# Query projection of the second attention in two-byte halves, split by GpSimd

## The diff under test

The normalised queries `QN` of a batch are split on GpSimd into a float16 copy and the float16 remainder (`QHL`), and the weight is split once in the same way (`WQ`, in the place of an integer weight of the second feed-forward that has been turned by then). TensorE turns both halves (eight float16 transposes instead of four float32 ones), ScalarE copies both, and the projection is three products of halves (high by high, weight low by query high, weight high by query low). VectorE's next use of `QN` waits for the split, and TensorE's turn waits for it too.

```diff
-        QTr = by_slot(H[:, :, :].rearrange("p t d -> p (t d)")[:, 2560:3584], DC)
+        QHL = H[:, :, :].rearrange("p t d -> p (t d)")[:, 3584:4096].bitcast(F16).rearrange("p (z c d) -> p z c d", z=2, c=QT)
+        QTr = H[:, :, :].rearrange("p t d -> p (t d)")[:, 2560:3584].bitcast(F16).rearrange("p (s n) -> p s n", s=2)
+        WQ = AT[:, 1].rearrange("p c d -> p (c d)").bitcast(F16).rearrange("p (z n) -> p z n", z=2)
...
+            def split_weights():
+
+                pool.wait_ge(s_("w1_ps"), 2)
+                w = AT[:, 0].rearrange("p c d -> p (c d)")
+                pc.step(pool.tensor_copy(WQ[:, 0], w))
+                pc.step(pool.tensor_tensor(WQ[:, 1], w, WQ[:, 0], ALU.subtract))
+
+            def split_query(b):
+
+                pool.wait_ge(s_("qn_ready"), b + 1)
+                if b >= 1:
+                    pool.wait_ge(s_("qt_ps"), b)
+                pc.step(pool.tensor_copy(QHL[:, 0], QN[:, b % 2]))
+                pool.tensor_tensor(QHL[:, 1], QN[:, b % 2], QHL[:, 0], ALU.subtract).then_inc(s_("q_split"), 1)
+
+            split_weights()
             rsqrt_batch("q", 0, 0)
+            split_query(0)
             rsqrt_batch("q", 1, 1)
+            split_query(1)
...
             for b in range(2, 5):
                 rsqrt_batch("q", b, b % 2)
+                split_query(b)
             pool.wait_ge(s_("values_clear"), 2)
             for b in range(3):
                 rsqrt_batch("q", 5 + b, (5 + b) % 2)
+                split_query(5 + b)
                 v_slot(b, b)
...
             def query_norm(b):
                 if b >= 2:
-                    dve.wait_ge(s_("qt_ps"), b - 1)
+                    dve.wait_ge(s_("q_split"), b - 1)
...
                 act.wait_ge(s_("qt_ps"), b + 1)
-                cp(QTr[:, b % 2].rearrange("p c d -> p (c d)"), bank(4 + b % 2)).then_inc(s_("qt_sb"), 1)
+                if b >= 2:
+                    act.wait_ge(s_("q_ps"), b - 1)
+                cp(QTr[:, b % 2], bank16(4 + b % 2)).then_inc(s_("qt_sb"), 1)
...
             def turn_query(b):
 
-                pe.wait_ge(s_("qn_ready"), b + 1)
-                four_transposes(bank(4 + b % 2), QN[:, b % 2]).then_inc(s_("qt_ps"), 1)
+                pe.wait_ge(s_("q_split"), b + 1)
+                to = bank16(4 + b % 2)
+                for z in range(2):
+                    for q in range(QT):
+                        for c in range(DC):
+                            at = z * 2 * D + c * S + q * P
+                            last = pe.transpose(to[:, at:at + P], QHL[:, z, q, c * P:c * P + P], ident16[:, :])
+                last.then_inc(s_("qt_ps"), 1)
...
                 for g in range(DC):
-                    for c in range(DC):
-                        last = mm(bank(7 - b % 2)[:, g * S:g * S + S], AT[:, 0, c, g * P:g * P + P], QTr[:, b % 2, c], start=(c == 0), stop=(c == DC - 1))
+                    n = 0
+                    for wz, xz in ((0, 0), (1, 0), (0, 1)):
+                        for c in range(DC):
+                            last = mm(bank(7 - b % 2)[:, g * S:g * S + S], WQ[:, wz, c * D + g * P:c * D + g * P + P],
+                                      QTr[:, b % 2, xz * 2 * D + c * S:xz * 2 * D + c * S + S], start=(n == 0), stop=(n == 5))
+                            n += 1
```

## What the kernel has to compute

```
x = x + tanh(g_xattn[0]) * L0_xattn(layernorm(x), ctx, ctx, mask)
x = x + tanh(g_ffn[0])   * L0_ffn(layernorm(x), w_gate, w_up, w_down)      # 4-bit weights, 16-bit activations
x = x + tanh(g_xattn[1]) * L1_xattn(layernorm(x), ctx, ctx, Wq, bq, Wk, bk, Wv, bv, Wo, bo)
x = x + tanh(g_ffn[1])   * L1_ffn(layernorm(x), clip_x, clip_d, w_gate, w_up, w_down)   # 8-bit

def L1_xattn(q, k, v, ...):            # 16 heads of 16
    Q = heads(q @ Wq.T + bq); K = heads(k @ Wk.T + bk); V = heads(v @ Wv.T + bv)
    return (softmax(Q @ K.T) @ V) @ Wo.T + bo
```

## Where the time went without the edit

| | before |
|---|---|
| median of 3 runs | 469.55 us |
| the profiled execution's own time | 467.4 us |
| its span | 465.5 us |
| TensorE busy | 408.7 us (88%) |
| VectorE busy | 365.1 us (78%) |
| ScalarE busy | 327.6 us (70%) |
| GpSimd busy | 139.3 us (30%) |
| mean granted TensorE clock | 0.98 |
| chain that ended last | PE 57%, DVE 25%, ACT 9%, issue 5%, POOL 2% |

### Profiler output for the unedited kernel

One profiled execution on the slowest core, in us unless ns is written; L12 is line 12 of the kernel. 1 busy time (PEld: TensorE's weight loads), 2 busy tenths in 40 slices (PEclk: granted clock), 3 DMA queues, 4 the chain that ended last, 5 costly groups with the idle time before them and its releaser, 6 DMA issues.

```text
span 465.5 us, 7799 instructions
## 1 busy us (share of the span) xinstructions
PE 408.7 (88%) x2737; PEld 256.5 (55%) x2737; DVE 365.1 (78%) x754; ACT 327.6 (70%) x470; POOL 139.3 (30%) x120
## 2 busy tenths in 40 slices
PE   2999899789999929988899888999999998869974
PEld 2889688545544404456788653545655554533343
DVE  2779957756877997997878876788898883477997
ACT  4747488686658886878577568787777778429970
POOL 3111199530006777540211104300110100005626
PEclk9999999999999968989999989999999999999999
DMA  8930100603100000000044212122022000000005
GB/s 260 347 117 0 46 0 2 180 29 128 33 3 0 0 0 1 0 1 0 1 131 131 58 39 67 34 68 69 7 63 68 1 0 1 1 0 0 2 0 182
DMA packets 35072, 24.09 MB, mean 52 GB/s; under 512 B 3552, under 2 KB 34400, under 8 KB 34912
## 3 DMA queue, kind: packets, MB, share of 16 engines
q1 hardware_dynamic: 34464, 23.67, 16.7%
q10 hardware_dynamic: 576, 0.00, 0.1%
HBM read 17.37 MB, written 6.29 MB: 51 GB/s over the span
## 4 chain that ended last, share of the span: by engine, by line
PE 57%; DVE 25%; ACT 9%; issue 5%; POOL 2%; DMA 1%; DVEq 0%; SPq 0%; ACTq 0%; POOLq 0%
PE PS L1472 15%; PE PS L1617 7%; PE PS L1570 5%; PE PS L1547 5%; PE PS L1605 4%; DVE GU L801 4%; PE PS L1563 3%; PE PS L1335 3%; PE PS L1381 3%; PE PS L1363 2%; PE PS L1638 2%; DVE gmx L955 2%; PE PS L1395 1%; PE PS L1402 1%; DVE GU L948 1%
## 5 line engine op out<-in xcount | busy, mean ns | idle before, releaser
L801 DVE TENSOR_REDUCE GU<-PS 128x2 f32<-128x512 f32 x128 | 82.2, 681 | 18.0 <-PE PS L1570 16.6
L1472 PE MATMUL PS<-KQ,W 128*128 128x512 f16 x396 | 89.6, 386 | 4.4 <-ACT GU L1174 3.8
L1258 ACT ACTIVATE GU<-PS 128x512 f32<-128x512 f32 x128 | 73.5, 598 | 26.5 <-PE PS L1605 24.8
L1472 PEld LDWEIGHTS PS<-KQ,W 128*128 128x128 f16 x396 | 38.8, 99 | 51.0 <-ACT GU L1174 4.1
L371 POOL TENSOR_TENSOR brstd<-bvare,half 128x2 f32<-128x2 f32 x16 | 11.9, 746 | 160.4 <-DVE bvare L872 105.4
L1010 ACT ACTIVATE GU<-PS 128x512 f32<-128x512 f32 (+1 forms) x64 | 40.0, 657 | 22.0 <-PE PS L1472 11.6
L1570 PE MATMUL PS<-GU 96*128 96x512 f16 x128 | 45.8, 384 | 9.4 <-DVE GU L801 5.7
L1605 PE MATMUL PS<-GU 128*128 128x256 f16 x256 | 48.3, 273 | 1.8 <-ACT GU L1258 1.5
L432 POOL TENSOR_TENSOR GU<-GU 128x1024 int32<-128x1024 int32 x12 | 28.1, 2357 | 32.2 <-DVE GU L706 32.2
L1605 PEld LDWEIGHTS PS<-GU 128*128 128x128 f16 x256 | 22.6, 98 | 21.8 <-ACT GU L1258 7.5
L1547 PE MATMUL PS<-W,GU 128*128 128x256 f16 x288 | 33.1, 272 | 1.4 <-issue 1.4
(11 more groups left out here) (211 smaller groups left out, 861.3 us busy)
## 6 DMA issues: line engine op xcount, KB each, us to landing
GU<-k_scratch SPq DMA_DIRECT2D x48, 64.0 KB, 2.4
GU<-q_scratch SPq DMA_DIRECT2D x24, 128.0 KB, 2.6
k_scratch<-KQ SPq DMA_DIRECT2D x4, 512.0 KB, 5.4
q_scratch<-KQ SPq DMA_DIRECT2D x32, 64.0 KB, 1.7
out<-H SPq DMA_DIRECT2D x16, 128.0 KB, 1.8
GU<-in_ctx SPq DMA_DIRECT2D x4, 256.0 KB, 3.5
GU<-in_mask_BxS_ik SPq DMA_DIRECT2D x1, 1024.0 KB, 7.5
ui<-in_ctx SPq DMA_DIRECT2D x4, 256.0 KB, 5.9
```

The source lines that it names most:

```text
L801: dve.tensor_reduce(NMX[:, c, 2 * u:2 * u + 2], bank(at + c).rearrange("p (e k) -> p e k", e=2), AX.X, ALU.max, negate=True).then_inc(s_(" ...
L1258: act.activation(PT[:, u, e].rearrange("p c q -> p (c q)"), bank(2 + e), ACT.Exp).then_inc(s_("pt_ready"), 1)
L1472: last = mm(out_, W0[:, n, wz, d * 768 + j * P:d * 768 + j * P + P], XT[xz][:, d, TW * c:TW * c + TW], start=(e == 0 and d == 0), stop=(e ...
```

## Timing with the edit

New time over old: 1.0065, so slower.

The changed kernel takes 472.0 us, the median of 20 runs (466.21 to 473.67); the kernel before, beside it, 469.64 us (465.92 to 470.53). The ratio is 1.0065, 95% interval 1.0038 to 1.0091: slower by 0.65%, inside the one per cent that was forecast, and the time lies inside the range.

The account below looks back on a forecast made before the run. TensorE was taken to bound the down-product stage once under way, others only its start. 1.9 + 1.2 - 3.4 = -0.3, plus about half a microsecond for stretched steps and 0.8 for the clock, gave 470.5 us, range 467 to 474.

Parts of the forecast that it names:

- The first wait: Before TensorE turns the first queries: two added GpSimd steps, about 0.55 and 1.1 us, with starts 1.9, wholly on the path: +1.9.
- The half microsecond that was added for steps stretched by VectorE's traffic: On GpSimd's split steps: VectorE's traffic stretches them, adding about half a microsecond to the time.
- The clock: After TensorE's wait before the first turn, 3.7 us: clock falls, costing 1.5 to 2 us, about as likely as not; 0.8 added.
- The third turn: Third queries, normalised 1.16 us before they are turned, with the delayed residual ahead of them: a stall of about 1.2 us.
- From the fourth batch on the split hides.: From the fourth queries on, the maxima lengthen TensorE's period, so GpSimd's split hides; no cost entered.
- The savings: Query projections: twelve two-byte matmuls for eight float32 records, 1.31 instead of 1.73 us, 0.42 less per batch.
- the equal cost of the transposes: Turning the queries on TensorE: eight two-byte transposes, at half of 0.109 us each, cost what four cost before.
- 3.4 over eight: Projections of all eight batches: 0.42 us less per batch, together 3.4 us less.
- ScalarE's copies "off the path": ScalarE's copies of the turned queries: they double in columns but lie off the path; no cost entered.

## Looking back

### Why the prediction was right, and which of its steps missed

The main cause of the measured loss, 0.65%, is the latency of GpSimd's split at the start of the stage, with the fall of TensorE's clock that the longer wait brings. Without the split, and with every transpose, copy and product of the change kept, the stage took 46.99 us against 50.78 with it and 47.75 before, and the kernel 464.61 us against 472.0 and 469.64. So the new products are a gain, and the split costs more than that gain. The 3.79 us of the stage are what these traces show of the split's price; the rest of the 7.4 between the two medians is not the stage's, and low clock in other places, which comes and goes between executions, is a part of it: between the two profiled executions 1.4 us lie in the attention and 1.2 in the last part, where the one without the split has no low clock from 269 us on until 460. (A turn, below, is TensorE's transposing of one batch's normalised queries; the stage runs from the first to the last down product.)

- **The first wait.** The two GpSimd steps were put at 1.9 us, wholly on the path. Right: 0.61 and 1.16 us with their starts moved the first turn by 1.98. The half microsecond that was added for steps stretched by VectorE's traffic was not needed: the means over eight batches are 611 and 1156 ns, against 0.55 and 1.1 us scaled down from longer ones. A subtraction of the same form, that of the weight at 204.85 us, did take 2.15 us while VectorE was busy with other operations; what stretched it was not tried.
- **The clock.** The prediction gave a fall behind the longer wait even chances, priced it at 1.5 to 2 us and entered 0.8. It fell: 0.50 from 227 to 229 us, and the down product took 5.61 instead of 3.93 us, +1.68. With sixteen matmuls put into the wait, and nothing else changed, the clock stayed at 1.00, the product took 3.93, and the kernel took 469.52 us. This was the term whose half entry left the forecast at 470.5 instead of about 471.4. The Trainium skill, in "TensorE: Matmul & The Clock Gate", Part 1, says that the throttled clock is the default which activity releases, and that the gate by activity knows two rates, half and full. The stretches at 0.50 and 1.00 agree.
- **The third turn.** A stall of about 1.2 us was forecast, from 1.16 us of slack and a residual that comes late; it was 1.51. The term was undersized by 0.3. With the clock kept up it was 1.31, so 0.2 of this goes with the slow down product; what the rest is was not resolved.
- **The second turn.** The prediction named no wait for it, and there was none. But the reason is that the first turn is late already. When the first batch's split was left out, the second turn waited 1.92 us for its own, and the clock fell there. The stage took 50.72 us, no less than with all splits (50.78).
- **"From the fourth batch on the split hides."** In the changed kernel it did. But with the first batch's split left out the fourth turn waited 1.25 us for its own, and in the attention the last batch's turn waited 0.76 us for its split once the clock had stayed up before it (the kernel with the sixteen matmuls). So it hides by a small margin, and partly behind time that the low clock takes.
- **The savings.** 0.42 us per projection was right to the last digit (1.31 for 1.73), and so was the equal cost of the transposes (0.45 for 0.44). "3.4 over eight" was right as a sum and wrong in its parts. Five projections lie in the stage and gave 2.10. Batch 5's gave 0.41, and batch 6's gave 0.85, since it ran at low clock both times (3.35 and 2.50 us). Batch 7's gave nothing: it takes 1.48 instead of 1.78 us, but starts behind a wait. The Trainium skill, in "FP8 and Floating Point Precision", TensorE Precision Notes, says that true float32 takes four passes through the array. The projection agrees: eight float32 records, two for each product, took 1.73 us, and 16 two-byte matmuls of 0.109 would take 1.75.
- **ScalarE's copies "off the path".** This step missed, by little. The copy of the last batch's turned queries grew from 0.59 to 1.03 us and stands in the chain at 277.32; the last projection starts behind it (278.40), TensorE waiting 0.31 us for it, and its saving does not show in the sum. That the copy is what took it was not tried by itself.

In the stage, 1.98 + 1.68 + 1.51 - 2.10 is +3.07 us, of 3.03 measured from first to last down product; 1.17 came back in the attention. That makes +1.86 in the profiled executions over what the change touches. The forecast had +1.0 there: the clock was 0.9 too low and the third turn's stall 0.3, and the half microsecond for stretched steps, which never came, made up for part of it. That much of the forecast's nearness is luck. The ratio of 1.0065 is 3.05 us, and the medians differ by 2.36. Most runs of the changed kernel took longer, at a lower mean clock, than the profiled one (0.963 to 0.969 against 0.972), and no profile shows where they had it, so how much of the measured loss is low clock outside the stage is not resolved.

### What to carry to other kernels

A step put between a producer and a pipeline costs its latency once at the start, even where it hides in steady state, and here taking it from the first item alone only moved the wait to the second. Price the idle time of TensorE twice there: as time, and as the clock that may fall behind it; sixteen matmuls that nobody reads, placed in the wait, gave the second part back (the down product took 3.93 us instead of 5.61). A projection of halves instead of float32 is worth having (0.42 us for each 256 x 256 x 256 product) when the halves come from an engine that is done before TensorE would ask.

### What the runs showed of the hardware

- The clock falls late. In the changed kernel TensorE had been idle for 3.78 us and back at work for some 1.3 us when the clock left 1.00 (an estimate: work resumed at 225.36, and the clock is 1.00 up to 226.5, 0.68 from there to 227, and 0.50 behind); the price, 1.68 us, fell on busy work.
- In the stage, one wait of 1.80 or 1.89 us brought no fall. Two of them, 1.89 and 1.92 us with 4.5 us of work between, did, and cost the same 1.68 us. Each is one profiled execution.
- The same waits do not always bring the same clock. At the start of the attention TensorE waited 0.80, 0.21 and 1.72 us in the changed kernel and, just as long, in the one with sixteen matmuls added in the stage. The clock fell in the first and not in the second (first line and second line):

```profile
271.00:273.00 2.00, 2.00 (x13) 0.51 0.45 131
271.00:273.00 2.00, 1.61 (x12) 1.00 0.26 72
```

- A saving can run into a transfer that nobody saw before: with the split gone, TensorE waited 1.08 us for queries on their way back from memory, in a place where it had never waited.
